# Reading tile numbers into registers four at a time in six places, and one placing product of the routing on GpSimd

## The edit

The 37 single loads, two ahead of each part of `front_h`, are replaced by ten loads of up to four registers in six places: three ahead of part 0 of step 5, one ahead of part 0 of step 6, then two each before `slot_products(5)`, before `last_out(0)` and before the first pair product. Each value keeps a check of its bounds. Of the routing, the product `chosen` (128 x 1024 elements) goes from VectorE in pass 1 to GpSimd, behind the residual of step 2, and VectorE's sum over it comes after `h_rest(s + 1, 3)` instead of ahead of `lead_stat(s + 2)`.

```diff
-SIGNED, MATCHED, SLOTTED, ROUTED = 3, 9, 34, 41
+SIGNED, MATCHED, SIZED, SLOTTED, ROUTED = 3, 9, 25, 33, 40
...
-            def tile_number():
-
-                n = len(tiles)
-                if n < SLOTS:
-                    if n == 0:
-                        te.wait_ge(tiles_in, 16)
-                    tiles.append(te.value_load(tile_i[0:1, n:n + 1], min_val=0, max_val=(NT - 1) * C))
+            def tile_numbers(groups):
+
+                te.wait_ge(tiles_in, 16)
+                for _ in range(groups):
+                    n = len(tiles)
+                    tiles.extend(nc.values_load_multi_w_load_instructions(
+                        tile_i[0:1, n:min(n + 4, SLOTS)], engines=(mybir.EngineType.PE,), min_val=0,
+                        max_val=(NT - 1) * C)[1])
...
                 for m in ms:
-                    if 4 <= s < 8:
-                        tile_number()
-                        tile_number()
+                    if m == 0 and s in (5, 6):
+                        tile_numbers(3 if s == 5 else 1)
...
             front_v(LAST, False)
+            tile_numbers(2)
             slot_products(5)
...
             slot_transposes(7)
+            tile_numbers(2)
             last_out(0)
...
             pair_transposes(1)
+            tile_numbers(2)
             for m in range(PAIRS):
...
             def route_chosen():
 
-                link(nc.vector.tensor_tensor(
-                    chosen[:, :, :, :],
-                    sizes[:, 1:1 + 2 * CLASSES, :].unsqueeze(2).broadcast_to([P, 2 * CLASSES, NJ, NT]),
-                    by_j(onehot[:, :, :]).unsqueeze(1).broadcast_to([P, 2 * CLASSES, NJ, NT]), ALU.mult))
+                assert done[0] == SIZED, done
+                dve.wait_ge(chosen_set, 1)
                 link(nc.vector.tensor_reduce(mine[:, 0:2 * CLASSES, :], chosen[:, :, :, :], AX_X, ALU.add))
...
                 if s == 0:
                     route_blocks()
-                elif s == 1:
-                    route_chosen()
                 lead_stat(s + 2)
                 h_rest(s + 1, 2)
                 lead_var(s + 2)
                 h_rest(s + 1, 3)
+                if s == 1:
+                    route_chosen()
                 state_rest(s, 2)
...
             for s in range(LAST - 1):
                 residual(s + 1)
+                if s == 1:
+                    pool.wait_ge(rv, SIZED)
+                    nc.gpsimd.tensor_tensor(
+                        chosen[:, :, :, :],
+                        sizes[:, 1:1 + 2 * CLASSES, :].unsqueeze(2).broadcast_to([P, 2 * CLASSES, NJ, NT]),
+                        onehot[:, :, :].rearrange("p t j -> p j t").unsqueeze(1).broadcast_to([P, 2 * CLASSES, NJ, NT]),
+                        ALU.mult).then_inc(chosen_set, 1)
```

More of the change, by code:

```diff
@@ L354, in mk_seq_kernel @@
         rconst = sem("rconst")
+        chosen_set = sem("chosen_set")
         tiles_in = sem("tiles_in")
```

## The computation

```python
def _L0_attn_ref(x, W1q, b1q, W2q, b2q, W1k, b1k, W2k, b2k, W1v, b1v, W2v, b2v, ln_w, ln_b):
    q = _mlp(x, W1q, b1q, W2q, b2q)          # gelu(x @ W1 + b1) @ W2 + b2
    k = _mlp(x, W1k, b1k, W2k, b2k)
    v = _mlp(x, W1v, b1v, W2v, b2v)
    scores = jnp.einsum('bid,bjd->bij', q, k) / scale
    scores = scores * jnp.tril(jnp.ones((T, T), dtype=scores.dtype))
    out = jnp.einsum('bij,bjd->bid', scores, v)
    return layernorm(out) * ln_w + ln_b

def _L0_ffn_ref(x, tile_sigs, W, b):
    scores = jnp.einsum('sp,tp->st', pe, jnp.sign(tile_sigs))
    idx = jnp.argmax(scores, axis=-1)        # one tile of 8 for each position
    y_all = jnp.einsum('bsd,tod->bsto', x, W) + b
    ...
    return out                               # y_all at [b, s, idx[s]]

x = x + _L0_attn_ref(_layernorm(x), ...)
x = x + _L0_ffn_ref(_layernorm(x), tile_sigs, W, b)
```

## The kernel as it stood

| | before |
|---|---|
| time, median of 3 runs (lowest to highest) | 305.23 us (304.56 to 308.21) |
| profiled execution: its own time, its span | 302.99 us, 301.3 us |
| busy: PE, PEld, DVE, ACT, POOL | 94%, 84%, 78%, 63%, 59% |
| chain that ended last: PE, DVE, POOL, issue | 78%, 10%, 4%, 3% |
| passes 0, 1, 2 of the loop | 27.92, 29.59, 28.05 us |
| passes 3, 4, 5 of the loop (12 register loads in each) | 28.39, 28.57, 28.57 us |
| pass 3: transposes start, first part of `front_h` starts | 120.40 us, 122.71 us |
| pass 4: transposes start, first part of `front_h` starts | 148.79 us, 150.72 us |

### Profiler output for the unedited kernel

One profiled execution on the slowest core, in us unless ns is written; L12 is line 12 of the kernel. 1 busy time (PEld: TensorE's weight loads), 2 busy tenths in 40 slices (PEclk: granted clock), 3 DMA queues, 4 the chain that ended last, 5 costly groups with the idle time before them and its releaser, 6 DMA issues.

```text
span 301.3 us, 5509 instructions
## 1 busy us (share of the span) xinstructions
PE 284.1 (94%) x1806; PEld 253.2 (84%) x1806; DVE 236.3 (78%) x547; ACT 188.9 (63%) x384; POOL 177.4 (59%) x238
## 2 busy tenths in 40 slices
PE   7999999999899999999999999999999898999960
PEld 6688988899689889888978898889898898999850
DVE  5867869799989978986897789679866879777650
ACT  2547667777577776778658766776877355786000
POOL 7892632190479185947545572749364576777771
PEclk9989999999999999999999999999999999999996
DMA  7908991003010311111031200026020450683220
GB/s 223 248 0 251 347 301 38 0 2 101 4 59 18 107 37 37 51 57 58 19 104 37 74 2 0 21 70 192 2 101 28 146 183 24 206 285 107 71 79 8
DMA packets 24209, 27.83 MB, mean 92 GB/s; under 512 B 4659, under 2 KB 22068, under 8 KB 24118
## 3 DMA queue, kind: packets, MB, share of 16 engines
q1 hardware_dynamic: 15910, 13.68, 15.4%
q0 software_dynamic: 3296, 8.64, 8.2%
q10 hardware_dynamic: 4976, 5.16, 5.1%
HBM read 13.95 MB, written 14.44 MB: 94 GB/s over the span
## 4 chain that ended last, share of the span: by engine, by line
PE 78%; DVE 10%; POOL 4%; issue 3%; ACT 2%; POOLq 0%; ACTq 0%
PE ring L486 41%; PE o_ps L486 12%; PE s_ps L486 7%; POOL out_dram L1742 4%; PE w_ps L486 3%; PE ring L495 2%; PE ring L514 2%; PE sc_ps L599 2%; PE ring L760 1%; DVE xnT L1146 1%; DVE xres L1218 1%; PE sc_ps L597 1%; PE w_ps L642 1%; DVE st L1225 1%; PE w_ps L599 1%
## 5 line engine op out<-in xcount | busy, mean ns | idle before, releaser
L486 PE MATMUL ring<-xnT,w_sp 128*128 128x512 f32 x288 | 74.8, 404 | 3.3 <-DVE hT L1151 1.4
L486 PEld LDWEIGHTS ring<-xnT,w_sp 128*128 128x128 f32 x288 | 52.7, 191 | 15.8 <-issue 3.3
L879 ACT ACTIVATE ring<-ring,b_cols 128x512 f32<-128x512 f32 x48 | 31.7, 660 | 30.2 <-PE ring L486 29.2
L486 PE MATMUL ring<-hT,w_sp 128*128 128x512 f32 x192 | 46.7, 398 | 0.0
L1151 DVE TENSOR_TENSOR hT<-ring,hT 128x512 fp32r<-128x512 f32 x48 | 32.4, 680 | 15.4 <-ACT hT L882 15.3
L486 PEld LDWEIGHTS ring<-hT,w_sp 128*128 128x128 f32 x192 | 35.7, 190 | 8.3 <-DVE hT L1151 0.2
L1677 POOL DMA_INDIRECT sorted_rows<-xres,slot_i x30 | 31.2, 1041 | 8.4 <-issue 6.6
L1643 POOL TENSOR_TENSOR vtok<-v,vtok 128x512 fp32r<-128x512 f32 x14 | 17.9, 1289 | 26.8 <-ACT vtok L899 26.8
L882 ACT CAST hT<-ring 128x512 fp32r<-128x512 f32 x48 | 28.2, 588 | 1.5
L1622 POOL TENSOR_SCALAR nm<-mv 128x4 f32<-128x4 f32 x7 | 1.6, 232 | 41.1 <-DVE mv L1140 41.1
L1742 POOL DMA_INDIRECT out_dram<-slot_rows x22 | 21.6, 982 | 6.7 <-issue 5.8
(11 more groups left out here) (249 smaller groups left out, 685.7 us busy)
## 6 DMA issues: line engine op xcount, KB each, us to landing
sorted_rows<-blank ACTq DMA_DIRECT2D x1, 5032.0 KB, 21.1
xt<-x SPq DMA_DIRECT2D x7, 512.0 KB, 3.4
slot_rows<-sorted_rows SPq DMA_DIRECT2D x22, 136.0 KB, 2.7
w_stage<-tile_w SPq DMA_DIRECT2D x8, 256.0 KB, 2.8
h<-sorted_rows SPq DMA_DIRECT2D x15, 136.0 KB, 3.2
xt<-x SPq DMA_DIRECT2D x2, 256.0 KB, 2.9
hT<-position_table POOLq DMA_DIRECT2D x1, 512.0 KB, 8.8
sorted_rows<-xres,slot_i POOLq DMA_INDIRECT x30, 2.5
```

The costliest lines, as they stand in the source:

```text
L486: last = te.matmul(o, lhs[k][a], rhs[k][c], start=start and k == 0 and i == 0, stop=stop and k == n - 1 and i == 2, skip_group_check=check)
L879: nc.scalar.activation(full, ring[(2 + m) % 3][:, :], ACT.Gelu, bias=b1c[:, m // 2, m % 2:m % 2 + 1]).then_inc(gelu, 1)
```

## Forecast, written ahead of the run

TensorE was taken to bound the loop's passes, and GpSimd the end from 252.30 us. 305.2 - 1.1 - 1.5 + 2.4 = 305.0 us, stated as 304.6 us because gains looked surer; range 302.6 to 306.6 us.

## Measured

New time over old: 1.0076, so slower.

| | before | after |
|---|---|---|
| median of the runs made side by side | 303.84 us | 305.89 us |
| ratio after to before, 95% interval | | 1.0076 (1.0054 to 1.0098) |
| span of the traced execution | 301.3 us | 304.8 us |
| start of pass 0 | 34.68 us | 33.63 us |
| passes 0, 1, 2 | 27.92, 29.58, 28.06 us | 28.68, 28.06, 28.06 us |

The kernel became 0.76% slower. The passes are the distances between the starts of the eight transposes in the timeline of TensorE, so the rows of the table add up to the spans: -1.05 + 0.76 - 1.52 + 0.00 - 0.50 + 5.49 - 0.50 + 0.82 = 3.50 us. Only pass 4 and the last part got longer by the change's doing. The first two differences nearly cancel and belong to this one execution: in the experiments pass 0 takes 27.9 us again.

The account below looks back on a forecast made before the run.

Parts of the forecast that it names:

- That TensorE bounds the passes: In the loop's passes TensorE has hardly an idle moment, so whatever holds it up moves everything behind it.
- the lump: Pass 4, three loads of four in a row: 3.0 us, 1.6 hidden, 1.4 exposed, with slower restart 1.7 us lost.
- The product on GpSimd: Pass 1: TensorE's wait of 1.08 us goes and the product, about 3 us, hides in GpSimd's idle time; gain 1.1 us.
- The single loads: Passes 3 to 5: the loads of before cost 0.5 us in each; removing them gains 1.5 us.
- The 1.6 us that were to hide: Pass 4: of 3.0 us for three loads, about 1.6 us hide ahead of the hidden layer.
- The clock: Pass 4: no term of its own; only a slower restart, taking the exposed 1.4 us to 1.7 us.
- The two loads ahead of the first late output: Last step: they begin about 243.6 us and end near 245.7, where the output began at 244.98; loss 0.7 us.
- the others: The remaining loads of four: the one in pass 5 hides and the others fall into waits, at no cost.
- a later start of GpSimd's last stretch: From 252.30 us GpSimd works without a break, so a shift of its start moves the end by as much.
- The rival that the prediction named: A load of four costs 1.8 us, exposing about 4 us in pass 4, 2.3 before the late output; about 309 us.

Follow-up runs that it names:

- a second trace: The changed kernel run once more with no edit, to get another trace of pass 4: 306.31 us, ratio to before 1.0101.
- a gap of 2.15 us: Against the changed kernel, two of the three loads stand ahead of part 0 of step 5, the third ahead of part 4: 303.78 us, ratio to before 0.9991.

## Afterwards

### Why the prediction was wrong

The main cause: the change reads 12 tile numbers in one row ahead of the hidden layer of step 5, with a check of bounds for each. TensorE's sequencer is busy with them for 4.8 us, TensorE stands still for 3.7 us, and its granted clock falls to half for 6.8 us in one trace and 3.4 us in another. That one pass took 34.06 and, in a second trace, 32.78 us, where the same pass without the checks took 27.92. With the three loads one by one ahead of three parts it took 28.24 us, and the kernel went from 0.76% slower than before to 0.46% faster.

The prediction forecast 0.6 us less than before; the kernel took about 2.3 us more.

- **That TensorE bounds the passes, so that a stall there moves the end: right.** In the trace all of the lump's time is found again at the start of the next pass, and none is given back later.
- **The product on GpSimd, forecast as a gain of 1.1 us: right, and a little small.** GpSimd had the idle time for its 3.12 us. Pass 1 went from 29.58 to 28.06 us, the length of its neighbours, so it gained 1.5 us: the wait of 1.08 us and the slower restart and waits around it. With this part of the change alone the kernel took 301.87 us, 0.33% less than before (interval 0.68% less to 0.01% more).
- **The single loads, forecast to have cost 0.5 us in each of three passes: right.** Passes 3 and 5 became 0.50 us shorter, and pass 4 could have been 0.65 us shorter (28.57 to 27.92).
- **The lump, forecast at 1.7 us: this step failed.** The load of four was put at 1.0 us from the lengths of its rows, 0.4 for the load and four times 0.15 for the bounds. It takes 1.56 us, since one check follows the other every 0.27 us and not every 0.15. Three take 4.8 us instead of 3.0, and the next matmuls came 3.3 us late instead of 1.4. The 1.6 us that were to hide did hide, though two starts behind that number were read 0.16 us too late (148.79 instead of 148.63 us for pass 4, 120.40 instead of 120.24 for pass 3) and their errors cancel. The Trainium skill, "Perfetto Trace Analysis", section "Sequencer-only Instruction (DRAIN, etc)", says that such a row holds only the execution, and that fetch, decode and the push behind it stand outside. The trace agrees: 0.146 and 0.018 us of rows in every 0.27 us. The trace before the change had the same spacing for single loads. One starts at 123.4 us, its check at 123.8 and the next load at 124.1, so load and check take 0.7 us, though their rows add up to 0.48:

```profile
L525 PEldq TENSOR_LOAD <-tile_i x1: 312/312/312, 123.4 to 123.4; - x1
L525 PEldq FUSED_REGOPS  x1: 146/146/146, 123.8 to 123.8; - x1
...
L525 PEldq TENSOR_LOAD <-tile_i x2: 296/302/307, 124.1 to 125.5; - x2
```

- **The clock wasn't in the sum at all, and this failed too.** It cost 2.8 us in one trace and 1.5 in the other, behind gaps of 3.71 and 3.67 us, and nothing behind a gap of 2.15 us. The prediction added the idle time as if the engine came back at full speed, but for the slower first matmuls. The Trainium skill, "TensorE: Matmul & The Clock Gate", section "What's actually happening", tells of a gate that grants 1.2 or 2.4 GHz by how busy the array has been. The granted clock of 0.50 behind the long gap and 1.00 behind the short one agree.
- **The two loads ahead of the first late output, forecast at 0.7 us, and the others at nothing: near in the sum by luck.** The last part, from step 7's transposes to the end, took 96.3 us instead of 95.5, and 95.46 us again with these loads and those ahead of the slot product made earlier. But in the trace only 0.46 us of the delay arises ahead of the output, and 0.39 us ahead of the slot product, where nothing was forecast. The two loads ahead of the output began 1 us earlier than forecast (36.9 instead of 37.8 us behind step 7's transposes) and took 3.0 us instead of 2.1, so they ended where forecast by two errors that cancel. That a later start of GpSimd's last stretch moves the end by as much was right: 0.86 us there, 0.82 at the end.

The terms with the measured sizes: -1.5 for the product, -1.65 for the single loads, +3.3 for the stall, +1.5 to +2.8 for the clock, +0.8 in the last step, which is +2.5 to +3.8 us. Two sets of runs gave +0.76% and +1.01%, 2.3 and 3.1 us. The lower end fits; whether the clock costs less still in most executions than in these two traces stays open. The rival that the prediction named, a load of four at 1.8 us, was near in the price of a load (1.56), but put its harm in idle time alone and came to 309 us.

### What to carry to other kernels

What a sequencer does for itself hides only in the small lead that it has over its engine. Here 1.6 us hid ahead of the hidden layer: three groups of four registers with their checks, made one by one in one pass (1.56 us each), cost 0.3 us together, and three in a row (4.8 us) cost 3.3 us of stall. So spread register loads over several places. Count the checks of bounds with the load: four registers are read in 0.34 us, and without the checks the three groups in a row cost nothing. Price a planned stall of TensorE by its idle time and by the clock behind it; a gap of 2.15 us came free of that here, gaps of 3.7 us did not.

### What the runs showed of the hardware that was not expected

- Reading four registers takes 0.33 us and reading one takes 0.30, but checks whose rows last 0.146 + 0.018 us repeat every 0.27 us.
- Around the same stall (3.71 and 3.67 us) the clock fell 0.7 us before the first matmul came back in one execution and 1.0 us behind it in the other, and stayed at half for 6.8 and 3.4 us.
- In the first trace after the change a small scan of VectorE in pass 0 took much longer than before, and pass 0 took 28.68 instead of 27.92 us. The timeline shows GpSimd's addition running beside it:

```profile
41.12 2.40 POOL L1638 TENSOR_TENSOR xres<-xt,row_stage 128x1024 f32<-128x1024 f32 x1
42.26 1.55 DVE L1290 TENSOR_TENSOR_SCAN w_stage<-keep,w_stage 128x128 f32<-128x128 f32 x1
```

In the second trace of the changed kernel GpSimd's addition came earlier, and the scan took 0.41 us, as before the change:

```profile
37.88 2.40 POOL L1638 TENSOR_TENSOR xres<-xt,row_stage 128x1024 f32<-128x1024 f32 x1
43.04 0.41 DVE L1290 TENSOR_TENSOR_SCAN w_stage<-keep,w_stage 128x128 f32<-128x128 f32 x1
```

So it is a matter of whether the two meet, and two traces of the same kernel differ in it. In the first trace the addition came 3.2 us later, since a small copy ahead of it on GpSimd waited 4.72 us for a DMA:

```profile
40.88 0.19 POOL L1738 COPY w_stage<-bias_c 128x2 f32<-128x2 f32 x1 [4.72 <-DMA bias_c<-tile_b]
```

That the longer pass 0 comes from the scan isn't shown. The Trainium skill, "GPSIMD Engine Reference", section "Specifications", says that GpSimd's interfaces to SBUF are shared with VectorE and collide with its instructions that have two SBUF inputs; the scan has two, and the trace agrees: the scan ended at 43.81 us, 0.29 us behind the end of the addition.
